# Second attention of a fused kernel: negated maxima added to the scores by a product with the identity, one exponential per strip, and the norm on ScalarE

**Trace summary.** One profiled execution on the slowest core, in us unless ns is written; L12 is line 12 of the kernel. 1 busy time (PEld: TensorE's weight loads), 2 busy tenths in 40 slices (PEclk: granted clock), 3 DMA queues, 4 the chain that ended last, 5 costly groups with the idle time before them and its releaser, 6 DMA issues.

```text
span 566.3 us, 13792 instructions
## 1 busy us (share of the span) xinstructions
PE 431.6 (76%) x4820; PEld 348.4 (62%) x4824; DVE 457.4 (81%) x1006; ACT 309.2 (55%) x743; POOL 226.7 (40%) x312
## 2 busy tenths in 40 slices
PE   3587786953699999999999828878798885187284
PEld 2477774631499999999998714666576663132042
DVE  2488887779579998998899644999979996989884
ACT  2377775630034454335535334879779995365570
POOL 5011110004536455555454278576666751000044
PEclk9999998875899999999999975979859995589877
DMA  7255552230012113112312189000000000000013
GB/s 240 109 196 200 201 210 95 83 116 1 29 38 67 62 59 116 64 57 65 114 58 56 57 178 151 17 10 20 19 9 19 19 1 2 1 0 0 0 48 102
DMA packets 25504, 40.90 MB, mean 72 GB/s; under 512 B 3488, under 2 KB 20160, under 8 KB 25472
## 3 DMA queue, kind: packets, MB, share of 16 engines
q1 hardware_dynamic: 17024, 24.97, 13.3%
q0 software_dynamic: 7680, 15.47, 10.3%
q10 hardware_dynamic: 768, 0.09, 0.1%
HBM read 31.22 MB, written 9.31 MB: 72 GB/s over the span
## 4 chain that ended last, share of the span: by engine, by line
PE 42%; DVE 25%; ACT 13%; issue 11%; DMA 4%; DVEq 2%; POOL 2%; SPq 1%; ACTq 0%; POOLq 0%
PE ps L715 17%; PE ps L726 7%; ACT region_w L1030 4%; ACT region_w L1039 3%; DVE nm L1415 2%; PE ps L791 2%; ACT region_w L940 2%; DMA xs<-in_x 2%; PE ps L801 2%; DVE region_w L1517 2%; PE ps L882 2%; DVE region_w L1422 2%; PE ps L622 2%; DVE region_w L1539 1%; PE ps L627 1%
## 5 line engine op out<-in xcount | busy, mean ns | idle before, releaser
L715 PE MATMUL ps<-region_r,region_x 128*128 128x128 f16 x1872 | 113.3, 221 | 3.6 <-DVE region_x L1339 2.1
L715 PEld LDWEIGHTS ps<-region_r,region_x 128*128 128x128 f16 x1872 | 109.7, 99 | 5.8 <-issue 3.1
L1030 ACT ACTIVATE region_w<-ps,nm 128x128 f32<-128x128 f32 x256 | 76.1, 418 | 12.5 <-DVE nm L1415 12.5
L483 POOL DMA_INDIRECT planes<-region_r,dest_i x39 | 48.2, 1235 | 70.5 <-DVE region_r L1332 70.5
L968 ACT ACTIVATE region_r<-ps 128x512 f32<-128x512 f32 x39 | 23.3, 598 | 76.8 <-PE ps L715 76.8
L726 PE MATMUL ps<-region_r 128*128 128x256 f16 x468 | 57.5, 273 | 1.9 <-DVE region_r L1327 1.9
L1422 DVE TENSOR_TENSOR region_w<-ps,region_w 128x512 f16<-128x512 f32 x64 | 43.9, 686 | 10.6 <-ACT region_w L1039 9.8
L801 PE MATMUL ps<-ident,region_w 128*128 128x128 f32 x256 | 49.9, 328 | 1.1
L1415 DVE TENSOR_REDUCE nm<-ps 128x4 f32<-128x512 f32 x64 | 43.5, 681 | 6.6 <-PE ps L791 6.6
L476 POOL DMA_INDIRECT xg_in<-rows_kept,source_i x39 | 40.0, 1026 | 21.7 <-issue 10.7
L726 PEld LDWEIGHTS ps<-region_r 128*128 128x128 f16 x468 | 44.1, 98 | 6.6 <-DVE region_r L1345 2.1
(11 more groups left out here) (241 smaller groups left out, 966.7 us busy)
## 6 DMA issues: line engine op xcount, KB each, us to landing
region_x<-in_experts SPq DMA_DIRECT2D x16, 768.0 KB, 4.4
xs<-in_x SPq DMA_DIRECT2D x4, 512.0 KB, 9.4
region_r<-in_ctxT POOLq DMA_DIRECT2D x16, 128.0 KB, 3.5
rows_kept<-region_x SPq DMA_DIRECT2D x16, 128.0 KB, 1.7
region_w<-in_ctxT SPq DMA_DIRECT2D x16, 128.0 KB, 2.1
out_x<-region_r SPq DMA_DIRECT2D x16, 128.0 KB, 1.7
xs<-planes POOLq DMA_DIRECT2D x2, 768.0 KB, 10.2
region_x<-planes SPq DMA_DIRECT2D x4, 256.0 KB, 4.3
```

The costliest lines, as they stand in the source:

```text
L483: pool.indirect_dma_start(out=planes[:, :], in_=y_out[:, n % 2, :], in_offset=None, out_offset=bass.IndirectOffsetOnAxis(ap=dest_i[:, n:n ...
L715: last = mm(bank(1 + 2 * k.p + n // HC)[:, n % HC * P:(n % HC + 1) * P], w[:, c, n * P:(n + 1) * P], xgT[:, k.p, (a + c) * P:(a + c + 1) * P],
L1030: last = act.activation(pr1[:, s % 2, j * P:(j + 1) * P], bank(4 + s)[:, j * P:(j + 1) * P], ACT.Exp, bias=nm1[:, s, j:j + 1])
```

**Old kernel.**

- median of 3 runs: 569.34 us (565.3 to 571.53)
- the profiled execution's own time: 567.96 us
- its span in the trace: 566.3 us
- granted TensorE clock, mean of the span: 0.880
- busy share: TensorE, VectorE, ScalarE, GpSimd: 76%, 81%, 55%, 40%
- first and last row maxima of the second attention start at: 344.7 and 471.5 us

**Reference program.**

```python
def _L1_xattn_ref(k, q, v, Wk, Wq, Wv):      # k = v = ctx_1024, q = _layernorm(x)
    kh = k.reshape(b, s, 16, 16); qh = q.reshape(b, s, 16, 16); vh = v.reshape(b, s, 16, 16)
    kh = jnp.einsum('bshd,ed->bshe', kh, Wk)
    qh = jnp.einsum('bshd,ed->bshe', qh, Wq)
    vh = jnp.einsum('bshd,ed->bshe', vh, Wv)
    scores = jnp.einsum('bqhd,bkhd->bhqk', qh, kh) / np.sqrt(16)
    attn = jax.nn.softmax(scores, axis=-1)
    return jnp.einsum('bhqk,bkhd->bqhd', attn, vh).reshape(b, s, 256)

x = x + _L1_xattn_ref(ctx_1024, _layernorm(x, axis=-1), ctx_1024, ...)
```

**Change tried.** The maxima are kept in f16. A product of the f16 identity with the maxima, each repeated over its 128 columns, adds them to the scores in the bank (the scores' accumulation now starts once per bank), and ScalarE then makes one exponential of 512 columns without a bias. TensorE's list of stages is reordered. The norm moves from VectorE, four tiles ahead, to ScalarE, three ahead, as scale and bias; GpSimd computes the bias, the negated mean times the root's inverse, behind its power. ScalarE's loop of tiles is unrolled.

```diff
--- before.py
+++ after.py
@@ -212,7 +212,7 @@
         pr1 = take([2, 4 * P])
         pTh, pTl = take([2, 4 * P], f16), take([2, 4 * P], f16)
         o1 = take([2, NH, DH])
-        nm1 = sb("nm1", [P, 4, 4])
+        nm1 = sb("nm1", [P, 4, 4], f16)
         rc1 = sb("rc1", [P, NH])
 
         stage = sb("stage", [P, IC * D])
@@ -305,8 +305,9 @@
         st_done = sem("st_done")
         c_xn, c_tr, c_trc, c_q, c_qc, c_ql, c_kh, c_kl, c_k, c_vv = [
             sem(n) for n in ("c_xn", "c_tr", "c_trc", "c_q", "c_qc", "c_ql", "c_kh", "c_kl", "c_k", "c_vv")]
-        c_s, c_sm, c_e, c_t, c_tc, c_tl, c_v, c_fin = [
-            sem(n) for n in ("c_s", "c_sm", "c_e", "c_t", "c_tc", "c_tl", "c_v", "c_fin")]
+        c_s, c_sm, c_sh, c_e, c_t, c_tc, c_tl, c_v, c_fin = [
+            sem(n) for n in ("c_s", "c_sm", "c_sh", "c_e", "c_t", "c_tc", "c_tl", "c_v", "c_fin")]
+        ln3_sq = sem("ln3_sq")
         d_rs, d_z, d_za, d_am, d_amr, d_sc, d_lk, d_q, d_qb, d_tr, d_trc = [
             sem(n) for n in ("d_rs", "d_z", "d_za", "d_am", "d_amr", "d_sc", "d_lk", "d_q", "d_qb", "d_tr",
                              "d_trc")]
@@ -546,7 +547,11 @@
                 pool.wait_ge(ln3_mv, n + 1)
                 nc.gpsimd.tensor_tensor(rstd[:, some], var_eps[:, some],
                                         minus_half[:, :].to_broadcast([P, some.stop - some.start]),
-                                        ALU.pow).then_inc(ln3_pw, 1)
+                                        ALU.pow).then_inc(ln3_sq, 1)
+                pool.wait_ge(ln3_sq, 2 * n + 1)
+                nc.gpsimd.tensor_tensor(ln_a[:, some], mean[:, some], rstd[:, some], ALU.mult).then_inc(ln3_sq, 1)
+                pool.wait_ge(ln3_sq, 2 * n + 2)
+                nc.gpsimd.tensor_scalar(neg_mr[:, some], ln_a[:, some], -1.0, None, ALU.mult).then_inc(ln3_pw, 1)
 
             for j in range(2):
                 pool.wait_ge(m_back[j], 16 * ((NT + 1 - j) // 2))
@@ -790,8 +795,15 @@
                                 strip = slice(32 * s, 32 * s + 32)
                                 last = mm(bank(4 + s)[:, 2 * c * P:(2 * c + 2) * P], a[k.p][strip, c, :],
                                           b[strip, k.p, c, :, :].rearrange("p a s -> p (a s)"),
-                                          start=(m == 0), stop=(m == len(terms) - 1))
+                                          start=(c == 0 and m == 0), stop=(c == DC - 1 and m == len(terms) - 1))
                     last.then_inc(c_s, 2)
+                return step
+
+            def c_shift(s):
+                def step(k):
+                    pe.wait_ge(c_sm, k.t * 4 + (s + 1))
+                    mm(bank(4 + s), ident_h[:, :], nm1[:, s, :].unsqueeze(2).to_broadcast([P, 4, P]),
+                       start=False, stop=True, skip_group_check=True).then_inc(c_sh, 1)
                 return step
 
             def c_ptrans(s):
@@ -823,16 +835,10 @@
                 return step
 
             pe.wait_ge(st_done, 1)
-            stages = []
-            for s in range(4):
-                if s % 2 == 1:
-                    stages.append((1, c_scores(s // 2)))
-                stages.append(((s + 1) // 4, c_ptrans((s + 1) % 4)))
-                if s == 1:
-                    stages.append((2, c_transposes))
-                if s == 2:
-                    stages.append((2, c_project))
-                stages.append((0, c_values(s)))
+            stages = [(0, c_ptrans(1)), (0, c_shift(3)), (0, c_values(0)),
+                      (1, c_scores(0)), (0, c_ptrans(2)), (2, c_transposes), (1, c_shift(0)), (0, c_values(1)),
+                      (0, c_ptrans(3)), (2, c_project), (1, c_shift(1)), (0, c_values(2)),
+                      (1, c_scores(1)), (1, c_ptrans(0)), (1, c_shift(2)), (0, c_values(3))]
             steps(pe, T, stages)
 
 
@@ -1014,6 +1020,14 @@
 
             nc.scalar.preload_act_table(ACT.Exp)
 
+            def c_norm(k):
+                at_least(act, c_tr, k.t)
+                for n in range(len(NORMED)):
+                    if k.t == NORMED[n].start:
+                        act.wait_ge(ln3_pw, n + 1)
+                act.activation(xn[:, 0, :], xs[:, k.t, :], ACT.Identity, bias=neg_mr[:, bass.ts(k.t, 1)],
+                               scale=rstd[:, bass.ts(k.t, 1)]).then_inc(c_xn, 1)
+
             def c_xcopy(k):
                 act.wait_ge(c_tr, k.t + 1)
                 act.copy(xT[:, 0, 0:D], bank(1 - k.p)[:, 0:D]).then_inc(c_trc, 1)
@@ -1024,13 +1038,9 @@
 
             def c_exp(s):
                 def step(k):
-                    act.wait_ge(c_sm, k.t * 4 + (s + 1))
+                    act.wait_ge(c_sh, k.t * 4 + (s + 1))
                     at_least(act, c_t, k.t * 4 + (s - 1))
-                    for j in range(4):
-                        last = act.activation(pr1[:, s % 2, j * P:(j + 1) * P],
-                                              bank(4 + s)[:, j * P:(j + 1) * P], ACT.Exp,
-                                              bias=nm1[:, s, j:j + 1])
-                    last.then_inc(c_e, 1)
+                    act.activation(pr1[:, s % 2, :], bank(4 + s), ACT.Exp).then_inc(c_e, 1)
                 return step
 
             def c_ptcopy(s):
@@ -1043,11 +1053,13 @@
             for s in range(4):
                 stages.append(((s + 2) // 4, c_exp((s + 2) % 4)))
                 stages.append(((s + 1) // 4, c_ptcopy((s + 1) % 4)))
+                if s == 0:
+                    stages.append((3, c_norm))
                 if s == 1:
                     stages.append((2, c_xcopy))
                 if s == 2:
                     stages.append((2, c_qcopy))
-            steps(act, T, stages)
+            steps(act, T, stages, peel=T)
 
             roots(2)
 
@@ -1396,12 +1408,7 @@
             nc.vector.memset(rc1[:, :], 0.0).then_inc(st_done, 1)
 
 
-            def c_norm(k):
-                at_least(dve, c_tr, k.t)
-                for n in range(len(NORMED)):
-                    if k.t == NORMED[n].start:
-                        dve.wait_ge(ln3_pw, n + 1)
-                normalise(xn[:, 0, :], k).then_inc(c_xn, 1)
+            def c_group(k):
                 for n in range(1, len(NORMED)):
                     if k.t == NORMED[n].start - 1:
                         gathered(n + 1)
@@ -1411,7 +1418,7 @@
                 def step(k):
                     b4 = bank(4 + s).rearrange("p (h s) -> p h s", h=4)
                     dve.wait_ge(c_s, k.t * 4 + (s + 1))
-                    at_least(dve, c_e, k.t * 4 + (s - 3))
+                    at_least(dve, c_sh, k.t * 4 + (s - 3))
                     nc.vector.tensor_reduce(nm1[:, s, :], b4, axis=AX.X, op=ALU.max,
                                             negate=True).then_inc(c_sm, 1)
                 return step
@@ -1450,7 +1457,7 @@
                 if s == 1:
                     stages.append((0, c_stats))
                 if s == 2:
-                    stages.append((4, c_norm))
+                    stages.append((4, c_group))
                 if s == 3:
                     stages.append((3, c_qlow))
             steps(dve, T, stages, peel=T)
```

**After the run.** Run time went up by 8.1%.

The changed kernel took 614.69 us (median of four runs, 611.65 to 626.47) against 569.47 us before: a ratio of 1.081, 95% interval 1.072 to 1.089, so 45 us slower.

What follows compares the result with a forecast made beforehand. TensorE was to bound the second attention at 7.2 us per tile, gaining nothing at full clock; halving the starving and clock losses takes tiles from 8 to about 7.6 us, 16 times 0.4 or 6 us less: 564 us, 8 in 10 553 to 575.

Steps and rivals of the forecast that it cites:

- the new order: TensorE's list, second attention: transposes, projection and other strips between each maximum and its use; half the losses gone, 6 us less.
- VectorE's slack: Second attention: VectorE, at 6.1 us per tile against TensorE's 7.2, has slack to catch up with the maxima.
- VectorE's relief: Second attention: VectorE loses the norm, 0.67 us per tile, going from 6.7 us busy to 6.1.
- ScalarE's exponential of 512 columns: Second attention: one exponential per strip at about 0.65 us replaces four at 1.19 us per strip.
- its norm: Norm added to ScalarE at an estimated 0.4 us; ScalarE still drops from 6.5 to some 4.7 us per tile.
- TensorE with the product: Second attention at full clock: TensorE's 6.2 us per tile plus 1.0 for four products makes 7.2 us.
- one product: TensorE product of 512 columns: 0.25 us, from 0.123 us for 256 columns; four per tile, about 1.0 us.
- TensorE is the bound at full clock: Second attention: TensorE at 7.2 us per tile becomes the bound, against VectorE's 6.1.
- its product takes back the gain: Second attention at full clock: with TensorE at 7.2 us per tile, the change gains nothing.
- TensorE would starve less: Rest of second attention, at 8 us per tile from starving and a fallen clock: half these losses go, about 7.6 us.
- the other side: Clock falls as before or more; 5 to 6 half-clock tiles pay 1.7 us each: 576 us; slower by over 1%, 0.21.

**Why the prediction was wrong.**

**The measured outcome and its cause.** The kernel went from 569.5 to 614.7 us, and the forecast was a gain of about 1% to 564 us. The main cause is two new waits in in-order queues, joined in one loop through every tile. On ScalarE the norm of a later tile stood in front of a ready exponential and waited for TensorE's transposes, 53 us over the traced run. On TensorE the new product stood waiting for maxima, 23 us, above all for those of strip 3, which VectorE made only after the low part of a transposed strip and the output of the tile before. At the full clock a tile of 128 tokens took 9.9 us instead of 7.0. Moving the norm behind the next exponential and two copies on ScalarE gave 595.5 us, taking the strip-3 maxima first on VectorE gave 588.0, and both moves together gave 571.3, with the kernel before at 572.9 beside them: the two waits are the whole loss. The single gains, 4.1 and 5.5 points of the ratio, sum to more than the 8.2 of both, as fits with waits that lie in the same loop.

The Trainium skill says, in "PSUM — Partial Sum Buffer", section "Engine vs sequencer instructions", that ScalarE's and VectorE's queues are strict FIFO and that matmuls keep program order. The trace agrees: the product for strip 3 was done by 462.9 us, and the exponential of that strip began at 465.28, after the norm in front of it.

**The step that failed.** The prediction held that the new order puts enough work between each maximum and its use, and that VectorE's slack would cover the rest. It named the order of TensorE's list alone. It didn't follow what stands ahead of the maxima in VectorE's list, and it put the norm on ScalarE at its work, an estimated 0.4 us, with nothing for a wait, where ScalarE then stood 53 us over the run. Before the change no work of TensorE needed a maximum directly; only ScalarE's did. In the changed kernel TensorE's wait before the strip-3 product was 1.2 us at the full clock.

**The sum of engine times.** VectorE's relief was sized well: 6.2 us per tile at the full clock with both moves, forecast 6.1 (its own terms, 6.7 less 0.67, give 6.0). ScalarE's exponential of 512 columns took 0.60 us, forecast 0.65; its norm took 0.60, forecast 0.4. TensorE with the product was busy 6.9 us per tile, forecast 7.2; one product took 0.39 us, forecast 0.25, but TensorE's busy time grew by only 0.7 us per tile, forecast 1.0. The step from there, that TensorE is the bound at full clock and that its product takes back the gain, was wrong: with both waits moved and the product cut from 512 to 32 columns the kernel took 572.8 us, no less than with the whole product. A loop of 7.4 us, in which TensorE and VectorE take turns at scores, maxima, product and values with one copy by ScalarE between them, sets the pace there, while TensorE and VectorE are each busy 6.2 to 6.3 us. With the whole product the loop is 7.6 us. It takes the place of the 7.0 us at which the kernel before ran with VectorE nearly full. With both moves the clock in the stage was higher than before the change, 0.90 against 0.83, as the forecast had hoped; by these paces the longer loop took that gain back, but no run shows this by itself.

**The clock.** The forecast was that TensorE would starve less and so keep its full clock more; the other side was priced at 576 us, with TensorE full at half clock (its terms, 5 to 6 tiles at 1.7 us, make about 9 us and not the 6 it added). The clock did fall, from a mean of 0.83 in the stage before (344.7 to 472.2 us) to 0.65 in the traced run (344.5 to 527.8 us), with the waits there, and TensorE was not full: busy 154.6 of 183.3 us. The stage before the change, then after it:

```profile
core 0: us, PE busy (x) PEld busy (x) DVE busy (x) ACT busy (x) POOL busy (x), PEclk, DMA share, GB/s
344.70:472.20 127.50, 110.26 (x1416) 83.08 (x1416) 112.25 (x232) 106.48 (x344) 79.89 (x136) 0.83 0.12 24
```

```profile
344.50:527.80 183.30, 154.61 (x1463) 103.82 (x1463) 106.83 (x218) 86.01 (x169) 80.55 (x142) 0.65 0.08 17
```

A tile that took 9.9 us at the full clock took 12.6 near the half. That is an amplifier and not the root. The 9.9 us stand at a granted clock of 1.00, and the two moves brought the stage to 0.90 (345 to 469 us). The traced run also shows the clock at its lowest: over the whole run it was granted 0.80, the other runs of the changed kernel 0.83 to 0.86, and later runs of the kernel before 0.84 to 0.87. And with the strip-3 maxima first on VectorE the clock was 0.88 to 0.90, above the kernel before, and 15 us of the loss were still there. How many of the 45 us the clock alone makes was not measured by itself.

**What to carry to other kernels.**

When an operation moves to another engine's queue, or a product starts to need another engine's result, write down what stands in front of it in every queue on its way and what each of those waits for; busy times per tile say nothing about it. Put an operation with a late input behind one that already waits for the same input, and a result that another engine stands waiting for ahead of work that nobody needs yet. A group with much idle time before it on an engine that isn't full is worth following: that engine can still hold the loop.

**What the runs showed of the hardware.**

Less work on TensorE gave no less time while it waited in each tile. With the product cut from 512 to 32 columns and the waits left, the granted clock was 0.50 in every window from 340 to 520 us. The kernel took 626.1 us, a ratio to the kernel before of 1.092 (1.084 to 1.100), where the whole product gave 614.7, 1.081 (1.072 to 1.089). The Trainium skill says, in "TensorE: Matmul & The Clock Gate", section "What's actually happening", that the clock gate is set by how busy TensorE has been recently. The direction of this pair of traces agrees: over the stage TensorE was busy 151.8 of 183.5 us at a granted clock of 0.50, and with the whole product 154.6 of 183.3 us at 0.65. Why the clock stayed down with so small a difference, the runs don't show.

The product of 512 columns took 379 to 390 ns at the full clock and 607 to 634 at the half; with 32 columns it took about 189 and 209 ns. At the full clock 480 columns fewer thus saved about 200 ns, or 0.42 ns a column, so of the 189 ns the 32 columns make only some 13 by this estimate.
